# Loading the next phase's weights and codes early, in a kernel of two attentions and two FFNs

## What was changed

- Two arenas of on-chip memory are shared by all phases. `region` holds an attention's probabilities and raw weights, or an FFN's gate codes and low-rank factors; `kept` holds an attention's split projection weights, or an FFN's raw chunks and small tables.
- The last batch of an attention issues the FFN's low-rank factors A and its first three chunks of codes, five positions before its last output projections. The last batch of f1 issues all weights of ab after its last gate and up product. The first cast of those weights in ab waits for the stores of f1, which read from `kept`.
- The first weights are split in pieces, each with its own signal: in aa by feature block, in ab into Q, K and V. The bias of ab's first projections is waited for behind their main products, and V's piece comes after the biases.
- The other weights of aa are split at position 8 (before: 15, 17, 19 and 21); in ab those of block 1 at position 5 (before: 3).
- At the entry of an FFN the first two chunks are converted ahead of the second factors, the low-rank products of the first tile come after both main products of it, and the signal that stands in for slot use Y2 comes before the second factors' splits.
- GpSimd's two maskings of a chunk are one instruction over both blocks.

```diff
+class Arena:
+
+
+
+    def __init__(self, ctx, nc, name, size):
+        self.nc, self.start = nc, -(-nc.sbuf_base // 32) * 32
+        self.slab = ctx.enter_context(nc.sbuf_tensor(name, [P, size // 4], F32))
+
+    def place(self, name, shape, dtype, at=0):
+        return self.nc.alloc_sbuf_tensor_at(name, shape, dtype, offset=self.start + at)
+
+
+def weight_views(region, kv_heads, units):
+
+    nu = (HEADS * HD + 2 * kv_heads * HD) // units
+    wn = units * nu + D
+    return region[:, 0:KD * wn].rearrange("p (f n) -> p f n", f=KD), nu, wn
+
+
+def load_first_weights(sp, region, w_dram, kv_heads, units, loaded):
+
+    raw, nu, wn = weight_views(region, kv_heads, units)
+    sp.dma_start(raw[:, :, 0:nu], w_dram[:, :, 0:nu]).then_inc(loaded[0], 16)
+
+
+def load_other_weights(sp, region, w_dram, kv_heads, units, loaded, fs):
+
+    raw, nu, wn = weight_views(region, kv_heads, units)
+    for f in fs:
+        sp.dma_start(raw[:, f, nu:wn], w_dram[:, f, nu:wn]).then_inc(loaded[1 + f], 16)
+
+
+RAWS = 3
+XA_AT = RAWS * INTER
+
+
+def raw_codes(raw, i, shape):
+
+    if len(shape) == 2:
+        return raw[:, i, 0:shape[1]]
+    return raw[:, i, 0:shape[1] * shape[2]].rearrange("p (f c) -> p f c", f=shape[1])
+
+
+def load_ffn_begin(sp, raw, xa_raw, gate_dram, up_dram, xa_dram, raw_loaded, xa_loaded):
+
+    sp.dma_start(xa_raw[:], xa_dram).then_inc(xa_loaded, 16)
+    for i, src in enumerate((gate_dram[:, :, 0:2 * P], up_dram[:, :, 0:2 * P], gate_dram[:, :, 2 * P:4 * P])):
+        sp.dma_start(raw_codes(raw, i, src.shape), src).then_inc(raw_loaded[i], 16)
...
-        w = sb("w", [P, 2, KD, WN], F32R)
+        wo = sb("wo", [P, 2, KD, D], F32R)
+        if rope:
+            wq = [kept.place(f"{name}_w{c}", [P, KD, OO], F32R, 4 * c * KD * OO)[:] for c in range(2)]
+        else:
+            wq = [kept.place(f"{name}_w0", [P, KD, OO], F32R)[:], sb("w1", [P, KD, OO], F32R)[:]]
...
-        OTHER_W = [max(head_at("P")) + 2 + 2 * f for f in range(KD)] if rope else [2, 3, 6, 6]
+        OTHER_W = [min(head_at("P")) + 1] * KD if rope else [2, 5, 6, 6]
+        FIRSTS = len(weight_pieces(HI))
...
-            if not handed:
+            if handed:
+                stale.wait_for_stores(sp)
+                sp.sem_inc(stores_settled, 1)
+            else:
                 for t in range(XB):
                     load(0, t)
-            sp.dma_start(wraw[:, :, 0:NU], w_dram[:, :, 0:NU]).then_inc(first_w_loaded, 16)
+                load_first_weights(sp, region, w_dram, kv_heads, units, w_sems)
...
+                                    if ahead == 5:
+                                        begin_next(sp)
...
-                for at in ((0,), (0,), (0, 384), (0, 384), (0, 256))[i]:
-                    last = pool.affine_select(out=chunk[:, at:at + P], in_=chunk[:, at:at + P],
-                                              compare_op=ALU.is_ge, fill=0.0, base=0, pattern=[[1, P]],
-                                              channel_multiplier=-1)
-                last.then_inc(cut_off.sem, 1)
+                blocks = chunk.rearrange("p (a n) -> p a n", n=P)[:, (slice(0, 1), slice(0, 1), slice(0, 4, 3),
+                                                                     slice(0, 4, 3), slice(0, 3, 2))[i], :]
+                pool.affine_select(out=blocks, in_=blocks, compare_op=ALU.is_ge, fill=0.0, base=0,
+                                   pattern=[[0, 1 if i < 2 else 2], [1, P]], channel_multiplier=-1)\
+                    .then_inc(cut_off.sem, 1)
...
-                for hi, raw in weight_pieces(HI):
-                    last = act.copy(hi, raw)
-                last.then_inc(w_hi_made, 1)
-                if biased:
-                    act.wait_ge(extra_loaded, 32)
-                    act.copy(biashi.bitcast(F32R), biasraw)
-                    act.copy(sel[:].rearrange("p a n -> p (a n)"), selraw[:, 0:(units + 1) * P])\
-                       .then_inc(extra_hi, 1)
+                if handed:
+                    act.wait_ge(stores_settled, 1)
+                for k, (hi, raw) in enumerate(weight_pieces(HI)):
+                    if biased and k == 2:
+                        act.wait_ge(extra_loaded, 32)
+                        act.copy(biashi.bitcast(F32R), biasraw)
+                        act.copy(sel[:].rearrange("p a n -> p (a n)"), selraw[:, 0:(units + 1) * P])\
+                           .then_inc(extra_hi, 1)
+                    act.copy(hi, raw).then_inc(first_hi, 1)
...
-                dve.wait_ge(w_hi_made, 1)
-                for (lo, raw), (hi, _) in zip(weight_pieces(LO), weight_pieces(HI)):
-                    last = dve.tensor_tensor(lo, raw, hi.bitcast(F32), ALU.subtract)
-                last.then_inc(w_lo_made, 1)
-                if biased:
-
-                    dve.wait_ge(extra_hi, 1)
-                    for a in range(2):
-                        cols = slice(a * NQ, (a + 1) * NQ)
-                        dve.scalar_tensor_tensor(out=bias_qk[:, cols].rearrange("p (d h) -> p h d", d=HD),
-                                                 in0=split_cols(biashi[:, cols]), scalar=selraw[:, (units + 1) * P:],
-                                                 in1=split_cols(biasraw[:, cols]), op0=ALU.mult, op1=ALU.add)
-                    dve.scalar_tensor_tensor(out=bias[:], in0=biashi, scalar=selraw[:, (units + 1) * P:],
-                                             in1=biasraw, op0=ALU.mult, op1=ALU.add).then_inc(extra_made, 1)
+                for k, ((lo, raw), (hi, _)) in enumerate(zip(weight_pieces(LO), weight_pieces(HI))):
+                    if biased and k == 2:
+
+                        dve.wait_ge(extra_hi, 1)
+                        for a in range(2):
+                            cols = slice(a * NQ, (a + 1) * NQ)
+                            dve.scalar_tensor_tensor(out=bias_qk[:, cols].rearrange("p (d h) -> p h d", d=HD),
+                                                     in0=split_cols(biashi[:, cols]), scalar=selraw[:, (units + 1) * P:],
+                                                     in1=split_cols(biasraw[:, cols]), op0=ALU.mult, op1=ALU.add)
+                        dve.scalar_tensor_tensor(out=bias[:], in0=biashi, scalar=selraw[:, (units + 1) * P:],
+                                                 in1=biasraw, op0=ALU.mult, op1=ALU.add).then_inc(extra_made, 1)
+                    dve.wait_ge(first_hi, k + 1)
+                    dve.tensor_tensor(lo, raw, hi.bitcast(F32), ALU.subtract).then_inc(first_lo, 1)
...
-                pairs = [(w[:, c, f, c0:c0 + NQ], xt[:, x_part, f, :])
-                         for f in range(KD) for x_part, c in THREE]
+                passes(pe, out, [(wq[c][:, f, c0:c0 + NQ], xt[:, x_part, f, :])
+                                 for f in range(KD) for x_part, c in THREE], stop=False)
+                if first:
+                    pe.wait_ge(extra_made, 1)
                 b_cols = bias_qk[:, a * NQ:(a + 1) * NQ]
-                pairs.append((b_cols, sel[:, u:u + 1, :].broadcast_to([P, NT, P])))
-                return passes(pe, out, pairs)
+                return passes(pe, out, [(b_cols, sel[:, u:u + 1, :].broadcast_to([P, NT, P]))], start=False)
...
-                                pe.wait_ge(w_lo_made, 1 + (KD if u else 0))
-                                pe.wait_ge(extra_made, 1)
-                            project_rows(out, u, QK.index(kind)).then_inc(banks.is_filled(where, (kind, u, 0, 0)), 1)
+                                if u == 0:
+                                    pe.wait_ge(first_lo, 1 + QK.index(kind))
+                                else:
+                                    pe.wait_ge(w_lo_made, KD)
...
-        codes = sb("codes", [P, 2, KD, INTER], F32R)
+        at = [4 * n for n in (KD * INTER, (KD + 1) * INTER, (KD + 2) * INTER, (KD + 2) * INTER + T, (KD + 2) * INTER + 2 * T)]
+        codes = [region.place(f"{name}_gate_codes", [P, KD, INTER], F32R), sb("up_codes", [P, KD, INTER], F32R)]
+        lr_b = [region.place(f"{name}_gate_b", [4 * RANK, INTER], F32R, at[0]),
+                region.place(f"{name}_up_b", [4 * RANK, INTER], F32R, at[1]), sb("down_b", [4 * RANK, D], F32R)]
+        lr_x = [region.place(f"{name}_gate_x", [4 * RANK, T], F32R, at[2]),
+                region.place(f"{name}_up_x", [4 * RANK, T], F32R, at[3]), sb("down_x", [4 * RANK, T], F32R)]
+        xa = region.place(f"{name}_xa", [P, KD, 2, 2 * RANK], F32R, at[4])
...
+                if last and handing:
+
+                    ring.read(sp, b, f"U{NI - 1}")
+                    next_weights(sp)
...
+            first_factor(-1)
             second_hi(0)
-            first_factor(-1)
             second_hi(1)
...
+            convert(0)
+            convert(1)
             second_scaled(0)
-            convert(0)
-            second_lo(0)
-            convert(1)
             dve.wait_ge(scales_loaded, 16)
...
+            first_factor(-1)
+            ring.emptied(dve, -1, "A")
```

(104 more changed lines are left out.)

51 lines of the change are left out of this document (20 added, 31 removed).

## The computation

```python
# x: [4, 512, 512] f32; 32 heads of 16; gate/up/down are 4-bit codes with a scale per row
x = x + attn_a(layernorm(x))    # GQA, 8 key heads, RoPE, causal softmax
x = x + ffn(layernorm(x))
x = x + attn_b(layernorm(x))    # 32 key heads, biases, causal softmax
x = x + ffn(layernorm(x))       # same weights as the first FFN

def _qlinear(x, q, scale, A, Bm):
    w = (q - 7.5) * (scale * 0.005)[:, None]
    return x @ w.T + 0.02 * (x @ A @ Bm)

def _L0_ffn_ref(x, ...):        # 512 -> 1376 -> 512
    h = silu(_qlinear(x, gate...)) * _qlinear(x, up...)
    return _qlinear(h, down...)
```

## Baseline

| | before |
|---|---|
| time, median of 3 runs | 1889.95 us (1889.94 to 1899.09) |
| profiled execution: time, span | 1892.44 us, 1890.7 us |
| granted TensorE clock, mean | 0.947 |
| PE busy | 1665.3 us (88%) |
| DVE busy | 1098.8 us (58%) |
| ACT busy | 861.6 us (46%) |
| POOL busy | 644.7 us (34%) |

### Profiler output for the unedited kernel

One profiled execution on the slowest core, in us unless ns is written; L12 is line 12 of the kernel. 1 busy time (PEld: TensorE's weight loads), 2 busy tenths in 40 slices (PEclk: granted clock), 3 DMA queues, 4 the chain that ended last, 5 costly groups with the idle time before them and its releaser, 6 DMA issues. The chain is left out here.

```text
span 1890.7 us, 31907 instructions
## 1 busy us (share of the span) xinstructions
PE 1665.3 (88%) x10736; PEld 1162.3 (61%) x10736; DVE 1098.8 (58%) x2394; ACT 861.6 (46%) x1530; POOL 644.7 (34%) x1926
## 2 busy tenths in 40 slices
PE   4889988989986999999578899889889878999997
PEld 4555655655644777877455566566466446777785
DVE  5677677677763854545455655654654627554542
ACT  3456546555553544535234443443443426354441
POOL 4445545445440312213124433433433412131211
PEclk8899999999988999999789999899899898999998
DMA  2000110100105410110433533433443326211010
GB/s 102 2 13 14 41 30 13 35 24 13 35 24 168 128 67 12 55 67 1 150 48 49 78 57 68 75 51 68 74 63 63 52 86 193 70 37 67 0 45 23
DMA packets 78121, 106.97 MB, mean 57 GB/s; under 512 B 13195, under 2 KB 49675, under 8 KB 77973
## 3 DMA queue, kind: packets, MB, share of 16 engines
q1 hardware_dynamic: 77972, 105.10, 23.2%
HBM read 62.34 MB, written 16.78 MB: 42 GB/s over the span
## 5 line engine op out<-in xcount | busy, mean ns | idle before, releaser
L242 PE MATMUL f_ring<-xt,f_codes 128*128 128x512 f32 (+1 forms) x1408 | 362.6, 400 | 13.9 <-DVE f_codes L1519 7.9
L242 PEld LDWEIGHTS f_ring<-xt,f_codes 128*128 128x128 f32 (+1 forms) x1408 | 264.6, 189 | 84.0 <-issue 8.7
L1433 POOL TENSOR_TENSOR f_ht<-f_work,f_ht 128x512 fp32r<-128x512 f32 (+1 forms) x88 | 114.5, 1305 | 519.6 <-ACT f_ht L1491 519.6
L859 ACT ACTIVATE aa_region<-aa_scores 128x512 f32<-128x512 f32 x320 | 184.6, 599 | 83.5 <-PE aa_scores L1152 80.5
L859 ACT ACTIVATE ab_region<-ab_scores 128x512 f32<-128x512 f32 x320 | 181.4, 601 | 79.6 <-PE ab_scores L1152 79.1
L1576 DVE TENSOR_TENSOR f_work<-f_ring,f_work 128x512 f32<-128x512 f32 (+1 forms) x176 | 120.6, 690 | 139.8 <-ACT f_work L1480 117.2
L712 POOL TENSOR_SCALAR_AFFINE_SELECT ab_region<-ab_region 128x128 f32<-128x128 f32 x512 | 140.2, 297 | 176.7 <-ACT ab_region L859 176.2
L1480 ACT ACTIVATE f_work<-f_ring,f_scales 128x512 f32<-128x512 f32 (+1 forms) x176 | 120.6, 685 | 171.0 <-PE f_ring L242 170.5
L242 PE MATMUL f_ring<-f_dcodes,f_ht 128*128 128x512 f32 (+1 forms) x704 | 174.4, 402 | 9.7 <-DVE f_down_x L1546 9.2
L712 POOL TENSOR_SCALAR_AFFINE_SELECT aa_region<-aa_region 128x128 f32<-128x128 f32 x512 | 136.6, 295 | 91.8 <-ACT aa_region L859 91.4
L1112 PE MATMUL ab_maxima<-ab_stacks 96*128 96x128 bf16 (+3 forms) x512 | 144.9, 320 | 25.7 <-DMA ab_stacks<-ab_parted 13.4
(11 more groups left out here) (183 smaller groups left out, 2943.6 us busy)
## 6 DMA issues: line engine op xcount, KB each, us to landing
ab_stacks<-ab_parted SPq DMA_DIRECT2D x192, 128.0 KB, 4.2
f_raw<-mid SPq DMA_DIRECT2D x32, 256.0 KB, 4.4
f_x<-mid SPq DMA_DIRECT2D x28, 256.0 KB, 4.0
f_raw<-in_gate_q SPq DMA_DIRECT2D x10, 512.0 KB, 5.5
f_raw<-in_up_q SPq DMA_DIRECT2D x10, 512.0 KB, 4.6
f_raw<-in_down_q SPq DMA_DIRECT2D x10, 512.0 KB, 3.8
aa_x<-in_x SPq DMA_DIRECT2D x18, 256.0 KB, 2.8
ab_x<-mid SPq DMA_DIRECT2D x18, 256.0 KB, 3.0
```

The lines of the kernel that those rows point to most:

```text
L242: mm = pe.matmul(out, w, x, start=start and i == 0, stop=stop and i == len(pairs) - 1)
L859: act.activation(probs[:, s // 2 % 2, SUB * (s % 2) + i, :], scores[:, sbk, :], ACT.Exp, scale=0.25).then_inc(scores_freed[sbk].sem, 1)
L1433: pool.tensor_tensor(ht[0:r, LO, n, :], hid[0:r, n % 2, :], ht[0:r, HI, n, :].bitcast(F32), ALU.subtract).then_inc(hid_lo.sem, 1)
```

## Timing with the edit

The edit saved 1.7% of the run time.

The changed kernel takes 1862.24 us (median of 4 runs, 1857.91 to 1864.23); the ratio to the kernel before is 0.9832, with a 95% interval of 0.9812 to 0.9851. The profiled execution took 1864.23 us, its span is 1862.1 us (before 1890.7), so 28.6 us are to be found in the two traces. The kernel before, measured beside it, took 1891.44 us (median of 4, 1889.94 to 1899.09).

The account below looks back on a forecast made before the run. The path was taken to run through TensorE at every hand-over between phases; 12 us at FFN entries, 9.5 at the second attention and about 6 at the first sum to 27.5, so 1889.95 becomes 1862.5; predicted 1862 us, range 1852 to 1871.

Parts of the forecast that it names:

- FFN entries: Entry of both FFN phases: waits for low-rank factors, first codes and slot signal shrink or vanish, 6 us each, 12 in all.
- the ring slot: FFN entries: its 2.5 us filler-signal wait goes, but the second hidden tile still waits for the slot the low-rank product holds.
- the second factors: FFN entries: the low-rank second factors are still loaded and split there, within the 6 us counted for each entry.
- Second attention, to its first projection: Second attention's entry: weights lie ready, cast waits about 3 us for stores, projection starts near 923.7 instead of 931.35: 7.5 us.
- Second attention, from the first projection to the first maxima: Second attention's start: the 3.65 us weight subtraction moves behind K's remainder and the regrouping, 2 us more.
- First attention's start: Start of the first attention: 5.5 us from moved splits plus 0.7 from first weights in pieces, about 6 us.
- the stage of the transposes: First attention's start: four subtractions and casts between stack copies make a 4.75 us stage; moving them gains 5.5 us.
- the first weights in four pieces: First attention's start: taking the first weights in four pieces gains 0.7 us.
- the first rotation: First attention's start: the gain of about 6 us is less if the moved splits delay this rotation.
- Steady lines: Inside the phases TensorE stays near 90% busy and loads moved there take nothing from it: 0.
- The masking: GpSimd's merged masking operation in the attentions is off the path: 0.
- The rival: Both attentions: earlier work and merged masking cost 0.07 us in each of 640 exponential steps, 45 us: 1907 us; slower 0.02.

## Review

### Why the prediction was right, and where it was not

The forecast was 1862 us, and the median is 1862.24. Two of its four terms held, one was too small, one failed, and what the forecast left out, up to 8 us in a stretch, cancelled. That the two numbers agree so closely is luck; that the gain lies at the phase boundaries is not.

**The main cause.** Before, TensorE stood still at every phase boundary for loads, casts and splits; the change took a good part of that off its path. Between landmarks of the traces the boundaries are worth 27.1 us of the 28.6: 8.0 at the first attention's start, 5.1 and 6.2 at the entries of the FFNs, 8.1 less 0.3 at the second attention's. Of these 27.1 us, 22.7 are less idle time of TensorE. Undone one by one, the parts came back: with the first attention's splits alone at their old positions its first row copy (where its steady line begins) came at 56.8 us (56.2 in the kernel before, 48.2 in the changed one), with the FFN loads alone put back the two entries took 9.9 us more, and with the biases alone ahead of the second attention's first projection it and the first maxima (the first products of the regrouped Q and K) came 3.9 and 4.3 us later.

**FFN entries, forecast 6 us each: right in size.** They gained 5.1 and 6.2. The wait for codes vanished, the one for the low-rank factors fell from 9.0 to 5.7 us for the two phases, and the ring slot and the second factors kept TensorE as forecast (4.4 and 3.6 us). Not forecast was that the new order lets TensorE wait longer for VectorE to empty a slot (4.5 us, before 1.0). Of the 11.3 us, 8.9 are less idle time (27.5 us before, 18.6 after) and 2.4 are shorter products, at a granted clock of 0.93 and 0.96 where it was 0.90 in both. With the factors and codes alone loaded at the phase's start again, the entries took 9.9 us more, 7.9 of them idle time, so nearly all of the gain hangs on the early loads. In that kernel the slot kept TensorE for 11.1 us, because VectorE converts the late codes before it splits the low-rank product. By difference the new order gives 1.4 us; no run tried it alone.

**Second attention, to its first projection, forecast 7.5: right, 8.1.** The cast began 2.2 us after the last store was issued (the estimate was 3), and the projection 2.4 us after the cast (1.8). About half of the gain is the early weights: with the weights loaded at the second attention's own start the projection came 3.9 us later. The other half is the biases off the path: with the biases alone waited for ahead of the projection it came 3.9 us later, too. The forecast counted the stores and the casts, and so both at once.

**Second attention, from the first projection to the first maxima, forecast 2 us more: wrong.** It took 21.1 us before and 21.5 after. The step that failed was that a weight subtraction of 3.65 us, which stood before K's remainder (what is left of K's projection once its high part is cast), holds back the regrouping and so the maxima. With it out of the way K's remainder did come sooner, 10.7 us after the first projection's start in place of 11.9. But the maxima wait for the last of twelve regrouping transfers of 128 KB, which land one behind the other. Before, they landed about 1.1 us apart from 9.2 to 20.9 us after the projection's start, the last of them issued at 14.4, so there was no gap that the subtraction could have made. After the change they landed from 9.0 to 21.2 us; 0.6 us were lost where the fourth waited for Q's remainder, behind the split of another weight block that had run beside the projection before.

Three more kernels bear this out. With the biases ahead of the projection Q's remainder came 1.5 us sooner than in the changed kernel and the maxima no sooner (21.9 us). With that other split moved back as well, a GpSimd subtraction of 8.59 us held up the issue of the last transfer until 23.3 us after the projection's start, and the maxima came at 26.6. With the weights loaded late the transfers landed 0.75 us apart, at 160 to 200 GB/s in place of 100 to 145, and the stretch took 17.7 us, so that the early weights' 3.9 us did not reach the maxima. Why those transfers were faster stays open.

**First attention's start, forecast 6 us: right in kind, too small.** It gained 8.0. The term that was mis-sized is the stage of the transposes, taken at 5.5 us: a round of it fell from 4.75 to 2.7 us, and the first maxima behind it start at 42.7 us in place of 50.5, 7.8 sooner. With the four splits alone at their old positions, the first row copy came at 56.8 us again. The 0.7 us for the first weights in four pieces did not come: the first projection starts 0.2 us sooner (18.03 us, before 18.25). The fear that the splits would delay the first rotation did not come true: it starts at 22.68 us, in the kernel before at 22.71.

**Steady lines, forecast 0: right on average, wrong in each.** The first attention's line and end lost 3.1 and 2.7 us, the second's line gained 7.8. Most of this follows the lower clock, summed as (1 - granted clock) times time: 25.3 us of it in place of 19.8 in the first line, 26.7 in place of 32.3 in the second. The end of the first attention shows it in one row. These are the same 48 products in the changed kernel, at a granted clock of 0.79:

```profile
567.45 13.87 PE L295 MATMUL aa_tasks<-aa_wo,aa_ct 128*128 128x512 f32 x48 [1.56 <-DVE aa_ct L1098]
```

And in the changed kernel with two masking instructions again, at a granted clock of 1.00:

```profile
563.38 11.15 PE L295 MATMUL aa_tasks<-aa_wo,aa_ct 128*128 128x512 f32 x48 [1.56 <-DVE aa_ct L1098]
```

In the changed kernel and six variants the first line took 510.0 to 518.4 us with 13.5 to 25.3 us of lower clock, the shortest with the least and the longest with the most; the second 573.8 to 580.4 with 25.7 to 33.5. Six of these seven have the merged masking; with two instructions the lines took 514.4 and 580.2 us, within both ranges. The lower clock isn't all of it: the second line of the kernel before took 582.2 us with 32.3 us of lower clock, 1.8 us longer than the 580.4 with 33.5, and TensorE stood idle for 63.1 us of it, against 58.4 to 61.4 in the seven others. What gave those 2 or 3 us wasn't found. So of the 28.6 us some 3 either way are where the lower clock fell; a single run can't price a part that small.

**The masking, forecast 0: neither refuted nor settled.** GpSimd was busy 50.6 us less, and with two instructions again the span of the profiled execution was 1860.4 us, 1.7 less than with the merged one. But it was the fastest of four runs, whose median was 4.4 us longer (7 to 10, each set against the kernel before measured beside it). The runs leave up to that much open.

**The rival** (earlier work starves the heads and the merged masking feeds the value products later, 1907 us) did not come: the starts of the four phases took 8.0, 5.1, 7.8 and 6.2 us less, and TensorE waited 1.3 us for the maskings in each attention, where it had waited 1.4 and 1.5.

### What to carry to other kernels

At a phase boundary, count what the first instruction of the next phase waits for, one behind the other: loads, stores that free the buffer, casts, and small operands such as biases. Taking away one of them pays only up to the next, here 3.9 us for the early weights and as much for the biases. Before you count on work that leaves a path, check that the wait behind it ends with that work: here the maxima waited for twelve transfers that landed one behind the other, and a subtraction of 3.65 us moved out of the way gave nothing. And price small parts by landmarks in the trace, not by the run's total, when a 500 us stretch moves by 8 us with the clock.

### What the runs showed of the hardware

A GpSimd subtraction of 128x512 that takes 1.15 to 1.3 us elsewhere took 8.59 us while VectorE ran weight subtractions nearly back to back from 920.35 to 930.80 us. In the changed kernel the same operation beside such a row took 1.31 us, and three of VectorE's subtractions took 3.06 us where they take 2.08. So either of the two can be the one that is late. That they hold each other up is read from these overlaps; no run tried it alone. The Trainium skill, "SBUF — State Buffer", section "SBUF: two separate sides", describes a port pair that these engines share as "an exclusive lock, not a bandwidth split", taken for a whole instruction. The trace agrees that one of them waits, but not for a single instruction of the other: VectorE's take 0.55 to 0.85 us each here, and GpSimd's was out for some 7 us, over a whole row of them.

The twelve regrouping transfers (128 KB each, within the chip's on-chip memory) moved at 100 to 145 GB/s for most of their time in the changed kernel, and at 160 to 200 in the kernel whose DMA engines came straight from another load. One profile shows it, and it was not expected.
